# Masks as extra rows of the score contraction, counts inside attention, and a new order of side work, in a four-layer cross-attention and expert network

## The diff under test

The keys' tile gets a second copy, and rows 97 to 124 of each copy hold the mask of one half of the queries; the matching rows of the query tile hold a one-hot pattern. A masked score product is made in two halves of the queries, each 112 columns wide, and the separate mask product is gone. The copies and the mask rows are filled by transfers. Counting the keys becomes a side item `C` in the elements of layers 0 and 1, with 48 products of 56 columns each. The side items' banks come from a simulation of how long each is held. VectorE leaves the low part of `K` until two further items have passed, or the bank is wanted. The mask by query moves to ScalarE (with two GpSimd passes in layer 2), and the normalizing of the output moves from VectorE to GpSimd. The value weights are 18 columns wide instead of 32.

```diff
+PE_US = {"S": 0.22, "K": 0.9, "V": 0.9, "M": 0.3, "D": 0.25, "C": 0.3}
+HELD_US = {"S": 1.1, "K": 2.0, "V": 1.3, "M": 1.3, "D": 1.2, "C": 0.7}
+def banks(n):
+    now, free, owner, at = 0.0, [0.0] * n, [None] * n, {}
+    def take(item):
+        nonlocal now
+        k = min(range(n), key=lambda b: free[b])
+        now = max(now, free[k]) + PE_US[item[0]]
+        at[item] = k, owner[k]
+        free[k], owner[k] = now + HELD_US[item[0]], item
...
# transfers
+        if masked:
+            sp.dma_start(dst, part.unsqueeze(1).broadcast_to([32, 2, KV])).then_inc(kq_in[g % 2], 16)
+            def spread_mask(g):
...
+                for part in range(2):
+                    sp.dma_start(kq[97:97 + SH, g % 2, part, :, 0:KV], mask_q[part * SH:(part + 1) * SH, g % 2, :]
+                                 .unsqueeze(1).broadcast_to([SH, QUADS, KV])).then_inc(rows_in[g % 2], 16)
...
# TensorE
+                elif kind == "C":
+                    pe.wait_ge(maskk_done, min(g, B) + 1)
+                    for kt in range(KT):
+                        of = ones_b[0:KK, :] if g < B else pad_k[0:KK, g - B, kt:kt + 1].broadcast_to([KK, P])
+                        last = by_columns(ps[:, bk, 0:S], of, mask_k[0:KK, kt, :], start=kt == 0, stop=kt == KT - 1)
...
-                    last = by_columns(dst, kq[:, g % 2, quad, kt * KK:kt * KK + P],
-                                      qb[:, g % 2, quad, :, :].rearrange("p h s -> p (h s)"), stop=not masked)
                     if masked:
-                        mt = mask_t[:, g % B, kt, :].unsqueeze(1).broadcast_to([P, HQ, S])
-                        last = by_columns(dst.rearrange("p (h s) -> p h s", s=S), id_mask[:, :], mt, start=False)
+                        for part in range(2):
+                            of = slice(part * SH, (part + 1) * SH)
+                            last = by_columns(dst.rearrange("p (h s) -> p h s", s=S)[:, :, of], kq[0:97 + SH, g % 2, part, quad, keys],
+                                              qb[0:97 + SH, g % 2, quad, :, of])
+                    else:
+                        last = by_columns(dst, kq[0:97, g % 2, 0, quad, keys], qb[0:97, g % 2, quad, :, :].rearrange("p h s -> p (h s)"))
...
-                    last = mm(ps[32 * j:32 * j + 32, BANK_PV, r * T:(r + 1) * T],
+                    last = mm(ps[32 * j:32 * j + VW, BANK_PV, r * T:(r + 1) * T],
...
-                elif kind == "count":
...
-                        last = mm(ps[:, 5, 0:TOK].rearrange("p (b s) -> p b s", s=S), ones_b[0:KK, :], mask_t[0:KK, :, kt, :], start=kt == 0, stop=kt == KT - 1)
...
# VectorE, attention
                         for item in in_order(slot):
+                            while waiting and (bank_of[item][1] == waiting[0][0] or item[0] == "D"):
+                                side(waiting.pop(0)[0])
+                            if item[0] == "K":
+                                waiting.append([item, 2])
+                                continue
                             side(item)
+                            if waiting and item[0] in "SVC":
+                                waiting[0][1] -= 1
+                                if waiting[0][1] == 0:
+                                    side(waiting.pop(0)[0])
...
-                        if kt == KT - 4 and g + 2 < G and (g + 2) // B in MASKED:
-                            mask_by_query(g + 2)
...
# VectorE, experts of layer 1
-                    if n == 1:
-                        mask_by_key(2, e)
```

More of the change, by code:

```diff
@@ L34 @@
 MASKED = (1, 2)
+SH = S // 2
+VW = 18
 MASK = -32768.0
@@ L134, in all_items @@
     return items
+PE_US = {"S": 0.22, "K": 0.9, "V": 0.9, "M": 0.3, "D": 0.25, "C": 0.3}
[8 more added lines that the diff above has]
+        free[k], owner[k] = now + HELD_US[item[0]], item
+    for item in FIRST_ITEMS:
+        take(item)
+    for g in range(G):
+        if g % B == 0:
+            for item in head_items(g):
+                take(item)
+        for slot in aux_slots(g):
+            for where, took in ((BEFORE, 0.4), (BETWEEN, 0.2), (HALFWAY, 0.2)):
+                for item in slot[where]:
+                    take(item)
+                now += took
+        if g % B == B - 1:
+            take(("D", g, 0))
+    return at
 TOP2 = ["v1", "eq1", "sc1", "m1", "oh1", "p2", "v2", "eq2", "sc2", "m2", "oh2"]
@@ L218, in program_order @@
     for l in range(L):
-        seq += [("ln", ln)] + [("count", l)] * (l in MASKED) + [("sim", 0)] * (l == 2) + [("turn", turn), ("q", l), ("out", l), ("ln", ln + 1)]
+        seq += [("ln", ln)] + [("sim", 0)] * (l == 2) + [("turn", turn), ("q", l), ("out", l), ("ln", ln + 1)]
         ln, turn = ln + 2, turn + 1
@@ L247, in build @@
     at = step_counts()
-    items = all_items()
-    place = {item: n for n, item in enumerate(items)}
+    place = {item: n for n, item in enumerate(all_items())}
     with ExitStack() as ctx:
@@ L259, in build @@
         BANK_PV, BANK_AUX, N_AUX = 4, 5, 3
+        bank_of = banks(N_AUX)
         TILE_BANKS = (5, 6, 7, 0)
@@ L360, in build @@
         qb_done = sem("qb_done")
+        pad_done = sem("pad_done")
         maskq_half = sem("maskq_half")
         maskq_done = sem("maskq_done")
-        mask_rows_done = sem("mask_rows_done")
-        maskt_done = sem("maskt_done")
+        tri_done = sem("tri_done")
+        rows_in = [sem(f"rows_in{i}") for i in range(2)]
+        maskT_in = sem("maskT_in")
+        maskk_done = sem("maskk_done")
+        keep_done = sem("keep_done")
+        hot_in = sem("hot_in")
         scores_done = sem("scores_done")
@@ L413, in turn_sources @@
                 if p[0] == "turn":
-                    q = [r for r in seq[:i] if r[0] not in ("count", "sim")][-1]
+                    q = [r for r in seq[:i] if r[0] != "sim"][-1]
                     out_.append((ln_io(q[1])[1], q))
@@ L420, in build, with keys_loaded, rows_loaded @@
         s_buf = big0[0:T, 3, :]
-        hbuf_T = keep
+        hbuf_T = spare
         qkv = big1[0:T, :, :].rearrange("p a c -> p (a c)")[:, 0:768].rearrange("p (t c) -> p t c", t=NT)
-        N_FILLS = 5
-        N_CONST = 14
+        N_FILLS, N_LATE_FILLS = 5, 2
+        N_CONST = 13
+        def keys_loaded(g):
+            return 16 * 12 * (g // 2 + 1)
+        def rows_loaded(g):
+            return 32 * ((masks_before(g) + 1) // 2)
         def ln_io(n):
@@ L456, in spread_keys, with mark_queries, load_mask_by_key @@
                     sp.wait_ge(scores_done, KT * (g - 1))
+                masked = g // B in MASKED
                 for quad in range(QUADS):
                     r = slice(32 * quad, 32 * quad + 32)
-                    for blk, part in enumerate((khi, klo, khi)):
-                        sp.dma_start(kq[32 * blk:32 * blk + 32, g % 2, quad, 0:KV], part[r, g % 2, :])\
-                            .then_inc(kq_in[g % 2], 16)
+                    for blk, part in enumerate((khi[r, g % 2, :], klo[r, g % 2, :], khi[r, g % 2, :])):
+                        dst = kq[32 * blk:32 * blk + 32, g % 2, :, quad, 0:KV]
+                        if masked:
+                            sp.dma_start(dst, part.unsqueeze(1).broadcast_to([32, 2, KV])).then_inc(kq_in[g % 2], 16)
+                        else:
+                            sp.dma_start(dst[:, 0, :], part).then_inc(kq_in[g % 2], 16)
+            def spread_mask(g):
+                sp.wait_ge(maskq_done, masks_before(g))
+                sp.wait_ge(pool_ready, N_FILLS + N_LATE_FILLS)
+                sp.wait_ge(scores_done, KT * (g - 1))
+                for part in range(2):
+                    sp.dma_start(kq[97:97 + SH, g % 2, part, :, 0:KV], mask_q[part * SH:(part + 1) * SH, g % 2, :]
+                                 .unsqueeze(1).broadcast_to([SH, QUADS, KV])).then_inc(rows_in[g % 2], 16)
+            def mark_queries():
+                sp.wait_ge(fills_done, 1)
+                sp.wait_ge(consts_ready, 1)
+                for buf in range(2):
+                    sp.dma_start(qb[97:97 + SH, buf, :, :, :].rearrange("p a h (v j) -> p (a h v) j", j=SH),
+                                 id16[0:SH, 0:SH].unsqueeze(1).broadcast_to([SH, 2 * H, SH])).then_inc(hot_in, 16)
+            def load_mask_by_key(b):
+                if b:
+                    sp.wait_ge(maskk_done, b)
+                sp.dma_start(maskT_u8[0:KK, :, :], a["maskT"][:, b, :, :]).then_inc(maskT_in, 16)
             def load_mask(g):
@@ L474, in _ @@
             spread_keys(1)
+            mark_queries()
+            load_mask_by_key(0)
             for l in range(L):
@@ L524, in rsqrt, with normalize, both_masks @@
                 nc.gpsimd.tensor_tensor(rstd[:, :], ve[:, :], mhalf[0:T, 0:NT], ALU.pow).then_inc(pool_step, 1)
+            def normalize(g):
+                pool.wait_ge(rden_done, g + 1)
+                cols = slice((g % B) * S, (g % B + 1) * S)
+                TT = nc.gpsimd.tensor_tensor
+                TT(o_all[:, :, cols], oc[:, :, :], rden[:, :, :], ALU.mult).then_inc(o_half, 1)
```

(64 more changed lines are left out.)

104 lines of the change are left out of this document (54 added, 50 removed).

## The program it belongs to

```python
# layer 1
scores = jnp.where(mask[:, None], -jnp.inf, q @ k.T / sqrt(8))
attn = jnp.where(jnp.isnan(softmax(scores)), 0.0, softmax(scores))
# layer 2
keep = padding_mask[:, None, None, :] & tri_mask[None, None, :, :]
attn = softmax(jnp.where(keep, q @ k.T * 128 ** -0.5, neg))
```

## Baseline

| | |
|---|---|
| Median of 3 runs | 1224.59 us (1224.02 to 1225.43) |
| Profiled execution | 1228.92 us, span 1227.0 us |
| Mean granted TensorE clock | 0.948 of full speed |
| TensorE products busy | 1081.6 us, 88% |
| TensorE weight loads busy | 824.7 us, 67% |
| VectorE busy | 771.1 us, 63% |
| ScalarE busy | 612.6 us, 50% |
| GpSimd busy | 158.1 us, 13% |

### One profiled run, no edit

How to read it: one execution, slowest core, us unless ns; L and a number is a source line. 1 busy time by engine, 2 the same in 40 slices (tenths; PEclk the granted TensorE clock), 3 DMA queues, 4 the chain that set the end, 5 groups by cost and what they waited for, 6 DMA issues and landing times.

```text
span 1227.0 us, 53451 instructions
## 1 busy us (share of the span) xinstructions
PE 1081.6 (88%) x24224; PEld 824.7 (67%) x24224; DVE 771.1 (63%) x1932; ACT 612.6 (50%) x836; POOL 158.1 (13%) x107
## 2 busy tenths in 40 slices
PE   6799899697987999999797799999976789999798
PEld 2477677475755888788574587877745466777567
DVE  8777775543157777774336687887376577786212
ACT  3576667142325655556232465555601366767432
POOL 5221110310012111100003211110000131210000
PEclk9899999777998999999899899999987899999899
DMA  6533234100211233233222023332320213231011
GB/s 192 146 86 91 85 99 114 38 1 14 87 53 33 74 88 90 76 93 84 54 84 71 32 76 88 85 79 67 92 54 1 77 25 107 75 94 43 2 52 43
DMA packets 32868, 87.16 MB, mean 71 GB/s; under 512 B 8736, under 2 KB 11797, under 8 KB 32514
## 3 DMA queue, kind: packets, MB, share of 16 engines
q1 hardware_dynamic: 32642, 83.75, 24.5%
HBM read 46.62 MB, written 0.23 MB: 38 GB/s over the span
## 4 chain that ended last, share of the span: by engine, by line
PE 59%; issue 19%; DVE 12%; ACT 8%; POOL 1%; DMA 1%; SPq 0%; POOLq 0%; DVEq 0%; ACTq 0%
PE ps L596 32%; PE ps L734 7%; PE ps L829 7%; PE ps L845 7%; ACT khi L929 3%; DVE mx_part L1240 3%; ACT probs L950 3%; DVE klo L1212 2%; DVE masked_scores L1236 2%; PE ps L701 1%; PE ps L801 1%; DVE big L1163 1%; PE ps L877 1%; ACT big L989 1%; PE ps L650 1%
## 5 line engine op out<-in xcount | busy, mean ns | idle before, releaser
L950 ACT ACTIVATE probs<-ps 125x896 f32<-125x896 f32 x384 | 350.0, 918 | 256.6 <-PE ps L596 255.9
L596 PE MATMUL ps<-khi,qn 128*32 128x500 f16 (+1 forms) x2880 | 288.1, 383 | 27.7 <-DVE klo L1212 11.1
L596 PE MATMUL ps<-qb,kq 128*32 128x224 f16 x6144 | 291.4, 262 | 5.0 <-ACT qb L942 4.0
L734 PE MATMUL ps<-probs,v_aug 125*32 125x112 f32 x6144 | 291.2, 260 | 3.2 <-issue 2.3
L1236 DVE CUSTOM_DVE_ANT_0 masked_scores<-ps,mask_q 112x500 f32<-112x500 f32 x384 | 242.2, 674 | 48.7 <-PE ps L596 47.5
L734 PEld LDWEIGHTS ps<-probs,v_aug 125*32 125x32 f32 x6144 | 209.3, 111 | 72.6 <-issue 52.2
L1240 DVE TENSOR_REDUCE mx_part<-ps 128x1 f32<-128x500 f32 x336 | 209.3, 672 | 47.7 <-PE ps L596 47.7
L596 PEld LDWEIGHTS ps<-qb,kq 128*32 128x32 f16 x6144 | 198.6, 98 | 21.7 <-issue 9.4
L596 PE MATMUL ps<-mask_t,id_mask 128*32 128x224 bf16 x3072 | 174.2, 262 | 0.8 <-issue 0.7
L596 PEld LDWEIGHTS ps<-khi,qn 128*32 128x32 f16 (+1 forms) x2880 | 96.0, 95 | 73.0 <-issue 18.5
L1212 DVE SCALAR_TENSOR_TENSOR klo<-ps,xb,khi 128x500 f16<-128x500 f32 x96 | 70.8, 739 | 90.3 <-ACT khi L929 89.1
(11 more groups left out here) (239 smaller groups left out, 1038.1 us busy)
## 6 DMA issues: line engine op xcount, KB each, us to landing
ctxT<-in_ctxT SPq DMA_DIRECT2D x32, 750.0 KB, 4.4
kq<-khi SPq DMA_DIRECT2D x256, 93.8 KB, 2.5
weights<-in_moe SPq DMA_DIRECT2D x24, 512.0 KB, 3.8
kq<-klo SPq DMA_DIRECT2D x128, 93.8 KB, 2.6
xw<-in_xw SPq DMA_DIRECT2D x4, 448.0 KB, 5.0
weights<-in_qkv SPq DMA_DIRECT2D x1, 1536.0 KB, 6.9
mask_u<-in_mask SPq DMA_DIRECT2D x16, 82.0 KB
mask_u<-in_pad SPq DMA_DIRECT2D x16, 82.0 KB
```

Of the source, the lines that this page charges most:

```text
L596: last = mm(out_[m:m + n], weights_[:, m:m + n], moving, start=start, stop=stop)
L734: last = mm(ps[32 * j:32 * j + 32, BANK_PV, r * T:(r + 1) * T], v_aug[0:KK, g % 2, kt, t8, :], probs[0:KK, n % N_PROBS, t8 * T:(t8 + 1) * ...
L950: A(probs[0:KK, n % N_PROBS, :].rearrange("p (a c) -> p a c", a=2), ps[0:KK, 2 * k:2 * k + 2, 0:448], ACT.Exp).then_inc(exp_done, 1)
```

## A guess before measuring

TensorE was taken as the nearest limit in the masked layers, VectorE close behind and, after the change, a floor near 23.5 us an element. Savings of 40 + 19 - 11 + 8 = 56 us gave 1168 us, range 1125 to 1205.

## On the chip

Change in run time: +2.4%.

The changed kernel takes 1251.62 us (median of 4 runs, 1248.69 to 1262.85) against 1225.01 us before: a ratio of 1.0235, 95% interval 1.0191 to 1.0280. The forecast was 1168 us. The profiled execution took 1251.46 us. One of the four runs with full-width products further down was in a slower state of the chip: its time is in the median in us, and the ratio leaves it out.

What follows compares the result with a forecast made beforehand.

Steps and rivals of the forecast that it cites:

- the mask products' time would be saved: Masked layers, TensorE: mask products gone, score products on half the columns; 4.6 us an element by columns, 3 us counted.
- the saved time would become time of the kernel: Masked layers: an element goes from 26 to 24 us, 2.5 us saved in each of 16 elements, 40 us.
- the floor of VectorE: Masked layers: 24 masked maxima at about 0.8 us and other VectorE work keep an element near 23.5 us.
- counting inside attention would cost 11 us: Attention elements: 48 small counting products added to each of 16 elements, about 0.7 us each, 11 us lost.
- The 8 us that dropping the separate counts and mask passes was to give back: Outside attention: the separate counting phases and the expert layer's mask passes go, giving back 8 us.
- The later low part of K and the new banks: Unmasked layers, element tail: delaying K's low part and choosing banks by holds saves 1.2 us in 16 elements, 19 us.
- The strongest way to the other side: Half-width products issue-bound at 24 ns, 768 counting products cost 18 us, keys' transfers delayed: about 1240 us; chance of slower 0.06.

Runs made afterwards that it cites:

- full-width products: Changed kernel, but a masked score product covers all 56 queries of a head, 16 products of 224 columns a tile for 32 of 112: 1186.94 us, 0.9653.

## Review

### Why the prediction was wrong

The main cause: in the masked layers TensorE came to be bound by the supply of its instructions, and the change kept the number of score instructions and added counts, while it halved the work in each: TensorE stood waiting on issue for 44.9 us in layer 1, against 1.4 us before. The forecast had 1168 us, measured were 1251.62 us, 2.35% more than before (1.91 to 2.80%).

**That the mask products' time would be saved was right as far as columns go.** The change replaces, for each tile of keys, 16 score products and 16 mask products of 224 columns by 32 score products of 112. The 32 take 0.40 us after the change, where the two sorts took 0.76 us before. The forecast took a part of that saving only, 3 of 4.6 us an element, because no row showed a product passing in less than 24 ns. They pass in about 12 ns.

**The step that failed is the next one: that the saved time would become time of the kernel, 2.5 us in each of 16 masked elements, down to the floor of VectorE.** The sum counted columns and time on the engines and put the supply of the instructions at nothing. In the trace after, TensorE stops in layer 1 ahead of 36 of 50 pieces of 127 or 128 products, in the middle of blocks that contain no wait, for up to 3.2 us. That distance, 256 instructions with the weight loads, is the size of a packet of the instruction queue (16.4 KB). Before the change 808 products of a masked element spread over 26 to 27 us, some 4.2 us for 128, and the next piece had nearly always come by then: 1.4 us of such waits on products in layer 1. After it the work of 128 products was over in 3.4 us (median), the next piece was often not there, and the waits came to 44.9 us in layer 1. The trace shows what a piece takes: its packet started 1.8 us (median) after the piece before had begun, lasted 1.0 us, and TensorE went on about 1.4 us after its end, 4.2 us together. So the 40 us forecast as a gain of the masked layers became a loss of 34 us. With the same columns in half as many score products, and all transfers left as the change makes them, the kernel took 1186.94 us, 0.9653 of before, and the waits in layer 1 fell to 12.1 us. That decides it: columns, bytes and streaming time (0.38 us for a tile's score products) are the same, and the number of products, with their loads, differs. The Trainium skill, in "Runtime: NRT & Kernel Launch", section "Instruction fetch mechanics", says that an engine's program comes in blocks of 256 instructions through a transfer queue of its own. The distance of 128 products with their loads between stops agrees with it. It also says that the cost of crossing a block is mostly hidden; here the measurement decides, and it was not.

**That counting inside attention would cost 11 us was too low, and for the wrong reason.** It was priced by products that pass one after another, 0.7 us an element. Their 48 products pass in 0.36 us, but they use up three eighths of a piece of instructions. Without them and the casts that feed them the kernel took 1228.12 us, 23.5 us less. 15 us of that lay in layer 1, where they came on top of the half-width products, and there 13.4 us were waits on issue. The rest, 5 us in layer 0 and 5.5 us ahead of the first element's output, does not show as such waits. The 8 us that dropping the separate counts and mask passes was to give back did not show either: outside the attention stretches the kernel took 583.9 us before and 582.3 us after.

**The added transfers were left out of the sum.** The change sends each masked element's keys twice, and its mask rows besides. With the keys copied once, and everything else as changed, the kernel took 1226.27 us, 2.4 points less. Sending the old kernel's keys a second time, to a buffer that nothing reads, cost it only 0.4%. So transfers lengthen the wait for instructions, and that becomes time mainly where TensorE is out of them. Starting the same transfers in four portions over the element before gained nothing (1255.24 us).

**The floor of VectorE was mis-sized.** A masked maximum was put at 0.8 us with read-back and gaps. With the supply of instructions relieved (keys copied once, full-width products, no counts) they start 0.60 us apart when their inputs are ready, a masked element takes 22.4 us and not 24, and the kernel 1142.91 us. The sum was also off in itself: 19 and 4 us less the 1.4 us taken off give 21.6 us, not a floor of 23.5, and from 26 to 24 us are 2 us saved, not 2.5. In one such element VectorE was busy for 18.3 us and TensorE's products for 21.2, so it is not shown that VectorE sets the 22.4 us. The saving that the forecast saw was there, and more; the form of the change lost it.

**The later low part of K and the new banks** were forecast to save 19 us in the unmasked layers. Layers 0 and 3 gained 3 and 6 us in the changed kernel, and 8 us each without the counts, 16 us in all and near the forecast. These runs do not part the later low part from the banks, the narrower value weights and the normalizing on GpSimd.

**The strongest way to the other side** named a bound by issue of 24 ns a product and the 768 counting products, and its 1240 us was the nearer number, by luck in part; it supposed a fixed time for each product, and the trace shows products at 12 and 8 ns with stops between pieces. The chance of 0.06 for it was far too small.

What stays open: why a packet starts only 1.15 us (median) after the piece before even when no transfer runs, why TensorE goes on only some 1.4 us after a packet's end, and whether the delay under load grows with bytes or with the number of transfers. That was not tried.

### What to carry to other kernels

Count a stage's TensorE instructions, not only its columns: where 128 products with their loads were over in 3.4 us (median of layer 1 after), stops appeared a fixed number of products apart, listed as "issue"; where they took 4.2 us (before), there were hardly any, and with 4.3 us and the change's transfers (full-width products) 12.1 us of waits were left in the layer. Splitting a product in two halves to save a second product keeps the instruction count; a form that makes fewer, wider products gains (0.9653 against 1.0235 here). Look at what the change does to the transfers in the same stage, since here the instruction packets started later where the transfer engines were busy (2.24 us after the piece before, against 1.15 us where they were idle).

### What the runs showed of the hardware that was not expected

- In four column groups, 32 products of 112 columns pass in 0.40 us and 48 products of 56 columns in 0.36 us, about 12 and 8 ns each with their weight loads (50 and 30 ns for four, one in each column group), as long as instructions are at hand.
- TensorE's instructions came in packets of 256 (24 packets fewer for 6,144 instructions fewer), and it could use them up faster than they came: 44.9 us of waits on products in one layer. No piece of that layer began sooner than 1.25 us after the end of its packet, and a packet lasted about 1.0 us.
- 1.1 MB more of transfers an element delayed the instructions whether it was sent in one run or in four portions (44.9 and 43.5 us of waits on issue in layer 1, against 34.4 us without it).
- VectorE's masked maxima of 674 ns, each followed by a read-back of 83 ns, start 0.60 us apart when their inputs are ready.
